# One transfer for A1, x evicted by token halves, and an S5 block's work reordered on TensorE, ScalarE and SyncE

**Profiler page.** One profiled execution on the slowest core, in us unless ns is written; L12 is line 12 of the kernel. 1 busy time (PEld: TensorE's weight loads), 2 busy tenths in 40 slices (PEclk: granted clock), 3 DMA queues, 4 the chain that ended last, 5 costly groups with the idle time before them and its releaser, 6 DMA issues.

```text
span 169.3 us, 2329 instructions; the slowest of 8 cores (166.6 to 169.3 us)
## 1 busy us (share of the span) xinstructions
PE 158.3 (93%) x826; PEld 128.3 (76%) x826; DVE 92.9 (55%) x270; ACT 70.8 (42%) x153; POOL 44.0 (26%) x71
## 2 busy tenths in 40 slices
PE   3959999999996999999999999999999999999990
PEld 3946436588425999984998998888899999999960
DVE  2983798989485786996597267232131116312043
ACT  3454606777108574643364493421134422322300
POOL 2450296200500673453045330000000391000011
PEclk9995988888887588888888888888888888888886
DMA  3999999999999900970400000000000001100003
GB/s 56 264 268 377 335 312 352 314 293 323 353 314 366 243 33 14 304 238 6 123 1 4 0 0 0 0 0 4 0 0 0 0 4 62 62 2 0 0 0 124
DMA packets 6395, 21.80 MB, mean 129 GB/s; under 512 B 624, under 2 KB 2416, under 8 KB 4720
## 3 DMA queue, kind: packets, MB, share of 16 engines
q1 hardware_dynamic: 6240, 21.53, 40.4%
q10 hardware_dynamic: 144, 0.13, 0.2%
HBM read 20.61 MB, written 1.05 MB: 128 GB/s over the span
## 4 chain that ended last, share of the span: by engine, by line
PE 88%; DMA 5%; DVE 2%; SPq 1%; ACT 1%; issue 1%; ACTq 0%
PE bank L715 11%; PE bank L716 10%; PE bank L720 10%; PE bank L529 10%; PE bank L530 10%; PE bank L531 10%; PE bank L554 5%; DMA mod_w<-h_mod 5%; PE bank L676 5%; PE bank L545 5%; PE bank L538 3%; PE bank L598 3%; PE bank L564 1%; PE bank L684 1%; PE bank L667 1%; SPq L359 1%
## 5 line engine op out<-in xcount | busy, mean ns | idle before, releaser
L954 DVE TENSOR_TENSOR h_lo<-bank,h_hi 128x256 fp32r<-128x256 f32 (+1 forms) x30 | 13.2, 441 | 54.7 <-ACT h_hi L781 54.7
L715 PE MATMUL bank<-u_hi,w_hi 128*128 128x256 f32 (+1 forms) x120 | 36.1, 326 | 1.6 <-ACT u_hi L787 1.6
L716 PE MATMUL bank<-u_hi,w_lo 128*128 128x256 f32 (+1 forms) x120 | 35.2, 318 | 0.0
L433 POOL TENSOR_TENSOR w_lo<-w_raw,w_hi 128x512 fp32r<-128x512 f32 x16 | 22.6, 1421 | 46.7 <-ACT w_hi L781 35.3
L715 PEld LDWEIGHTS bank<-u_hi,w_hi 128*128 128x128 f32 x120 | 27.0, 225 | 3.5 <-issue 2.2
L716 PEld LDWEIGHTS bank<-u_hi,w_lo 128*128 128x128 f32 x120 | 26.9, 224 | 1.6 <-issue 0.3
L529 PE MATMUL bank<-w_hi,h_hi 128*128 128x512 f32 x64 | 27.9, 435 | 0.2 <-DVE h_lo L954 0.2
L530 PE MATMUL bank<-w_lo,h_hi 128*128 128x512 f32 x64 | 27.8, 435 | 0.0
L531 PE MATMUL bank<-w_hi,h_lo 128*128 128x512 f32 x64 | 27.7, 433 | 0.0
L781 ACT ACTIVATE h_hi<-bank 128x256 fp32r<-128x256 f32 (+1 forms) x30 | 12.0, 399 | 34.1 <-PE bank L531 34.0
L910 ACT ACTIVATE bank<-bank,small 128x256 f32<-128x256 f32 (+1 forms) x30 | 13.9, 462 | 28.8 <-PE bank L720 28.1
(11 more groups left out here) (167 smaller groups left out, 195.2 us busy)
## 6 DMA issues: line engine op xcount, KB each, us to landing
w_raw<-h_w SPq DMA_DIRECT2D x7, 1024.0 KB, 18.9
mod_w<-h_mod SPq DMA_DIRECT2D x6, 1024.0 KB, 20.2
prefix<-h_prefix SPq DMA_DIRECT2D x4, 256.0 KB, 4.7
mod_w<-h_mod SPq DMA_DIRECT2D x2, 512.0 KB, 9.3
x<-h_x SPq DMA_DIRECT2D x4, 256.0 KB, 10.4
w_raw<-h_w SPq DMA_DIRECT2D x2, 512.0 KB, 24.0
b_raw<-h_b SPq DMA_DIRECT2D x1, 512.0 KB, 10.5
c_nat<-h_c SPq DMA_DIRECT2D x1, 512.0 KB, 16.5
```

Of the source, the lines that this page charges most:

```text
L433: return nc.gpsimd.tensor_tensor(o, a, b, ALU.subtract)
L715: nc.tensor.matmul(hidden(step), w1_hi[g][:, k, part], u_hi[:, k, tokens(step)], start=(j == 0), stop=False)
L716: nc.tensor.matmul(hidden(step), w1_lo[g][:, k, part], u_hi[:, k, tokens(step)], start=False, stop=False)
L954: return nc.vector.tensor_tensor(o, a, b, op)
```

**Timings so far.**

| what | before |
| --- | --- |
| time, median of 2 runs | 170.81 us (170.63 to 171.0) |
| profiled execution, its own time | 171.14 us |
| span of its slowest core | 169.3 us (cores: 166.6 to 169.3) |
| TensorE busy | 158.3 us (93% of the span) |
| VectorE busy | 92.9 us (55%) |
| ScalarE busy | 70.8 us (42%) |
| GpSimd busy | 44.0 us (26%) |
| share of TensorE in the chain that ended last | 88% |
| TensorE's waits by the profile | small 2.9 us, A1 weights 2.0 us, u_hi 1.6 us, others 0.4 us |
| granted TensorE clock, mean by core | 0.817 to 0.839 |

**Reference program.**

```python
mod = t @ Wm + bm
shift_a, scale_a, gate_a, shift_ff, scale_ff, gate_ff = jnp.split(mod, 6, axis=-1)
y_mod = _ln(y) * (1 + scale_a[:, None]) + shift_a[:, None]
a_y = _s5(y_mod, ...)         # Bu = u @ B_bar; scan over time; 2 Re(C x) + D_diag * u
y = y + gate_a[:, None] * a_y
scale_c, shift_c = jnp.split(t @ Wc + bc, 2, axis=-1)
y_norm = _ln(y) * (1 + scale_c[:, None]) + shift_c[:, None]
y_mod = y_norm * (1 + scale_ff[:, None]) + shift_ff[:, None]
h = jax.nn.gelu(y_mod @ W1 + b1)
ff_y = h @ W2 + b2
return y + gate_ff[:, None] * ff_y
```

**Patch.**

- A1's weights come in one transfer of 1 MB where they came in two of 512 KB, in the same layout as the other modulations; the prefix tiles that VectorE normalises are turned ahead of the A1 rows, and the prefix's B products go by chunk of k, both parts of a chunk together, the first of them ahead of the second A1 turn. The warm-up transposes are 56 where they were 50.
- VectorE normalises x's first two tiles and ScalarE the last two. The turned x lies in four banks by token half, and ScalarE evicts four 128x256 pieces for the first half, copies the gate row, and evicts four for the second half.
- The two products by SPAN_S of the far half of the prefix table move from VectorE to ScalarE.
- The first half's C products go tile by tile, and the last two chunks of the second half's B product move from behind the C products to behind the feed-forward modulations.
- The feed-forward modulation rows are turned ahead of y.
- The high parts of steps 0 and 1 both go ahead of the low parts of steps 0 and 1.
- The gate row: before, ScalarE scaled the unit matrix to four diagonal blocks, TensorE multiplied ones by them, and ScalarE copied the result; now SyncE stores the gate column to DRAM and loads it broadcast to 128 partitions.

```diff
@@ -274,14 +272,14 @@
...
         C_BANK = 6
-        BEFORE_DATA = 50
+        BEFORE_DATA = 56
         A1_BANKS, S1_BANKS, GATE_BANKS = ((0, 1), (2, 3)), (6, 7), (6, 7)
-        PRE_ON_VECTOR = X_ON_VECTOR = range(TILES // 2, TILES)
+        PRE_ON_VECTOR, X_ON_VECTOR, X_ON_SCALAR = range(HTILES, TILES), range(HTILES), range(HTILES, TILES)
         FF_ROW_BANK, FF_COL_BANK = 0, 1
...
-        def x_bank(k):
-
-            return bank[k]
+        def x_turned_chunk(h, k):
+
+            return bank[2 * h + k // 2][:, (k % 2) * HTOK:(k % 2 + 1) * HTOK]
...
@@ -328,12 +326,10 @@
...
-        FF_BANK = 2
-
...
         SKIP_SECOND_AT = 2
-        FF_MOD_AT, FF_GATE_AT, GATES_AT = 14, 19, 22
+        FF_MOD_AT, GATES_AT = 14, 22
...
@@ -358,9 +354,7 @@
...
             sp.dma_start(cond[:], cond_in).then_inc(cond_loaded, 16)
-            for n in range(2):
-                part = slice(n * KD * HTOK, (n + 1) * KD * HTOK)
-                sp.dma_start(mod_w[:, A1, part], mod_in[A1, :, part]).then_inc(a1_loaded[n], 16)
+            load_mod(A1)
             sp.dma_start(b_raw[:], b_in).then_inc(b_loaded, 16)
...
@@ -397,6 +391,12 @@
...
                 .then_inc(ff_gate_loaded[1], 16)
+            sp.wait_ge(ff_col_ready, 1)
+            sp.dma_start(gate_row.rearrange("k p -> p k"), params(GF), allow_slow_non_contiguous=True)\
+                .then_inc(ff_col_stored, 16)
+            sp.wait_ge(ff_col_stored, 16)
+            sp.dma_start(ff_row[:], gate_row.rearrange("k p -> (k p)").unsqueeze(0).to_broadcast([P, D]))\
+                .then_inc(ff_row_ready, 16)
             for n, (i, cols) in enumerate(PIECES):
...
@@ -510,7 +510,7 @@
...
-            pool.wait_ge(ff_row_ready, 1)
+            pool.wait_ge(ff_row_ready, 16)
             pool.wait_ge(b2_loaded, 16)
...
@@ -538,19 +538,20 @@
...
-            def pre_b_product(c):
-
-                for k in range(KD):
-                    pe.wait_ge(pre_u_ready, k + 1)
+            def pre_b_products(k):
+
+                pe.wait_ge(pre_u_ready, max(k, 1) + 1)
+                for c in range(2):
                     last = nc.tensor.matmul(bank[PRE_B[c]][:], b_raw[:, k, c], pre_u[:, k],
                                             start=(k == 0), stop=(k == KD - 1))
-                last.then_inc(pre_b_done, 1)
+                    if k == KD - 1:
+                        last.then_inc(pre_b_done, 1)
...
                 for k in ks:
-                    pe.wait_ge(u1_ready, k + 1)
+                    pe.wait_ge(u1_ready, h * KD + max(k, 1) + 1)
                     last = nc.tensor.matmul(bank[OWN_B[h][c]][:, 0:HTOK + extra], b_raw[:, k, c], u1_half(k, h, extra),
...
@@ -567,10 +568,10 @@
...
-                pe.wait_ge(a1_loaded[n], 16)
+                pe.wait_ge(mod_loaded[A1], 16)
                 for k in range(KD):
                     strip = slice(k * STRIP, (k + 1) * STRIP)
-                    at = (n * KD + k) * HTOK
+                    at = k * D + n * HTOK
                     last = nc.tensor.matmul(bank[A1_BANKS[n][0]][strip, 0:HTOK], cond[:, k], mod_w[:, A1, at:at + HTOK],
...
@@ -606,43 +607,42 @@
...
-            def wide_row(dst, done):
-
-                for k in range(KD):
-                    last = nc.tensor.matmul(dst[:, tile(k)], ones[:], diag[:, k], start=True, stop=True)
-                last.then_inc(done, 1)
-
             pe.wait_ge(small_loaded, 16)
...
             pe.wait_ge(cond_loaded, 16)
+            for n, i in enumerate(PRE_ON_VECTOR):
+                pe.wait_ge(pre_late_normed, n + 1)
+                turn(pre_bank, prefix, i, pre_turned)
             a1_rows(0)
-            pe.wait_ge(pre_late_normed, 1)
-            turn(pre_bank, prefix, PRE_ON_VECTOR[0], pre_turned)
-            a1_turn(0)
-            pe.wait_ge(pre_late_normed, 2)
-            turn(pre_bank, prefix, PRE_ON_VECTOR[1], pre_turned)
             pe.wait_ge(pre_normed, 1)
             turn(pre_bank, prefix, 0, pre_turned)
-            a1_rows(1)
+            a1_turn(0)
             pe.wait_ge(pre_normed, 2)
...
                 nc.tensor.transpose(pre_bank(k)[:, tile(1)], prefix[:, 1, tile(k)], unit).then_inc(pre_last_turned, 1)
+            a1_rows(1)
+            pe.wait_ge(b_loaded, 16)
+            pre_b_products(0)
             a1_turn(1)
-            pe.wait_ge(b_loaded, 16)
-            for c in range(2):
-                pre_b_product(c)
+            for k in range(1, KD):
+                pre_b_products(k)
             pe.wait_ge(pre_u_ready, KD)
...
             pe.wait_ge(a1_ready, 2)
-            for i in X_ON_VECTOR:
-                pe.wait_ge(x_late_normed, X_ON_VECTOR.index(i) + 1)
-                turn(x_bank, y, i, x_turned)
+            def turn_x(i):
+                for k in range(KD):
+                    last = nc.tensor.transpose(x_turned_chunk(i // HTILES, k)[:, tile(i % HTILES)], y[:, i, tile(k)], unit)
+                last.then_inc(x_turned, 1)
+
+            for n, i in enumerate(X_ON_VECTOR):
+                pe.wait_ge(x_late_normed, n + 1)
+                turn_x(i)
             pe.wait_ge(s1_rows_copied, 1)
             turn_rows(S1_BANKS[1], s1_cols_turned)
-            for i in range(X_ON_VECTOR.start):
-                pe.wait_ge(x_normed, i + 1)
-                turn(x_bank, y, i, x_turned)
+            for n, i in enumerate(X_ON_SCALAR):
+                pe.wait_ge(x_normed, n + 1)
+                turn_x(i)
             mod_rows(GA, GATE_BANKS[0], gate_rows_done)
...
@@ -667,16 +667,11 @@
...
-            def c_products(h):
-
-                pe.wait_ge(c_ready, 2)
-                for c, ready in enumerate((states_ready, minus_im_ready)):
-                    pe.wait_ge(ready, h + 1)
-                    for i in range(h * HTILES, (h + 1) * HTILES):
-                        last = nc.tensor.matmul(tile_bank(i)[:], z[:, 2 + c, tile(i)], c_gated[:, c], start=False,
-                                                stop=(c == 1))
-                        if c == 1:
-                            last.then_inc(c_done, 1)
+            def c_product(i, c):
+
+                last = nc.tensor.matmul(tile_bank(i)[:], z[:, 2 + c, tile(i)], c_gated[:, c], start=False, stop=(c == 1))
+                if c == 1:
+                    last.then_inc(c_done, 1)
...
@@ -689,34 +684,41 @@
...
             own_b_product(1, 1, range(0, KD // 2))
-            c_products(0)
-            own_b_product(1, 1, range(KD // 2, KD))
+            pe.wait_ge(c_ready, 2)
+            pe.wait_ge(states_ready, 1)
+            for i in range(HTILES):
+                c_product(i, 0)
+                pe.wait_ge(minus_im_ready, 1)
+                c_product(i, 1)
             pe.wait_ge(rotated_in, 1)
             ff_modulations()
+            own_b_product(1, 1, range(KD // 2, KD))
+            ff_turn()
             for i in range(HTILES):
                 turn_y(i)
-            ff_turn()
...
-            def w1_product(step):
+            def w1_high(step):
                 first, end, f = SCHEDULE[step]
...
                     pe.wait_ge(w1_split, f + 1)
-
-                of_half = end // HTILES - 1
                 for j, k in enumerate((*ACT_CHUNKS, *DVE_CHUNKS)):
...
                         of_engine = u2_hi_done if k in ACT_CHUNKS else u2_late_hi_done
-                        pe.wait_ge(of_engine, of_half * (KD // 2) + j % (KD // 2) + 1)
+                        pe.wait_ge(of_engine, (end // HTILES - 1) * (KD // 2) + j % (KD // 2) + 1)
                     nc.tensor.matmul(hidden(step), w1_hi[g][:, k, part], u_hi[:, k, tokens(step)], start=(j == 0), stop=False)
                     nc.tensor.matmul(hidden(step), w1_lo[g][:, k, part], u_hi[:, k, tokens(step)], start=False, stop=False)
+
+            def w1_low(step):
+                first, end, f = SCHEDULE[step]
+                g, part = f // GROUP, tile(f % GROUP)
                 for j, k in enumerate((*DVE_CHUNKS, *ACT_CHUNKS)):
                     if step in (0, ALONE):
-                        pe.wait_ge(u2_lo_done, of_half * KD + j + 1)
+                        pe.wait_ge(u2_lo_done, (end // HTILES - 1) * KD + j + 1)
                     last = nc.tensor.matmul(hidden(step), w1_hi[g][:, k, part], u_lo[:, k, tokens(step)], start=False,
...
@@ -743,25 +745,31 @@
...
-            for step in range(STEPS):
-                w1_product(step)
+            for step in range(LAG):
+                w1_high(step)
+            for step in range(LAG):
+                w1_low(step)
+            for step in range(LAG, STEPS):
+                w1_high(step)
+                w1_low(step)
                 if step >= LAG:
...
                 if step == C_SECOND_AT:
-                    c_products(1)
+                    pe.wait_ge(states_ready, HALVES)
+                    for i in range(HTILES, TILES):
+                        c_product(i, 0)
+                    pe.wait_ge(minus_im_ready, HALVES)
+                    for i in range(HTILES, TILES):
+                        c_product(i, 1)
```

(59 more changed lines are left out.)

**Outcome.** New time over old: 1.095, so slower.

| what | before | after |
| --- | --- | --- |
| time, median | 170.79 us (10 runs, 170.39 to 172.15) | 187.17 us (11 runs, 186.46 to 188.0) |
| ratio | | 1.095, 95% interval 1.092 to 1.098 |
| span of the slowest profiled core | 169.3 us | 186.2 us |
| TensorE busy | 158.3 us (93%) | 158.2 us (85%) |
| TensorE waits for h_lo | 0.2 us | 15.0 us |

The kernel became 9.5% slower, 16.4 us. TensorE works as long as before; it stands idle for 17 us more.

The account below looks back on a forecast made before the run. TensorE, busy 158.3 of 169.3 us, was taken to bound the kernel. Gains of 1.0 + 1.0 + 0.4 + 0.3 - 0.8 + 0.5 = 2.4 us gave 168.4 us, expected between 166.9 and 170.4.

Parts of the forecast that it names:

- gate store and gate load: Gate row's way through DRAM, with the moved table products: claimed to lie off TensorE's path, given no time in the sum.
- worst case: Slower side, 174.5 us: clock low and bank wait whole, prefix products 2 us later, gates 3 us late; chance 0.03.
- wide row: Gate row's product on TensorE: holds 1.06 us of the chain and leaves TensorE, 1.0 us gained.
- The front: Kernel start and first B group: prefix tiles turned before A1 rows gain 0.3 us, x by halves about 0.4 us.
- evicting x by halves: First B group, spread over 2.57 us where the next two take 4.39: about 0.4 us gained.
- The turned rows ahead of y: Before the first feed-forward matmul: VectorE derives parameters while y is turned, so the 1.64 us wait shrinks by about 1.0.
- High parts first: At step 2: first hidden block finishes late, GELU and h_lo hold its bank, a new wait of about 0.8 us.
- The clock: From 54 to 60 us, averaging 0.63: a shorter wait may spare the drop, up to 1.4 us, counted as 0.5.

**Why the prediction was wrong.**

**The main cause.** The kernel is 16.4 us slower since the gate column goes to DRAM as 512 single elements of 4 bytes that lie side by side. The DMA engines were through with their packets within 0.5 us, but the completion came 17.8 us after SyncE began to wait for it, and the broadcast load took 5.7 us more: 24 us from column to row, where ScalarE and TensorE had needed 7.5 (column at 126.5, row at 134.0 us). The row came at 152.4 us, GpSimd's bias rows needed it, VectorE's first gate needed those, and the h_lo behind that gate in VectorE's program was what TensorE waited 13.9 us for. With this part alone put into the kernel before, the ratio was 1.12; with it alone taken back from the changed kernel, the ratio fell to 1.014; with the store made of four runs of 512 bytes, through the same DRAM and the same load, store and load took 5.2 us and the long wait was gone. Why the completion of such a store takes so long stays open.

**The step that failed.** The prediction said that gate store and gate load lie off TensorE's path, and gave them no time in the sum; in its worst case they came 3 us late. No row was behind that. The profile before had the other side of the account: the row was ready at 134.0 us, GpSimd needed about 6 us from it, and the first gate ran at 140.30, 0.1 us after GpSimd was done. From there the slack can be counted in the trace of the changed kernel. TensorE wanted the h_lo at 146.4 us; the gate ahead of it and the h_lo itself take 1.75 us, GpSimd's rows 6.1. So the row had to be there by 138.5 us, 10 us after the column at 128.4. The way through ScalarE and TensorE took 7.5 us and the store of four runs with its load 5.2, both within it; the store of single elements with its load took 24, and the 14 us over are the wait. The trace before had no store of single elements with a stride, from which the 24 could have been read; the flag in the diff that allows a slow non-contiguous transfer was the only sign.

Without this step the forecast would still have missed. With the gate row on TensorE again and all else changed, the kernel took 156.88 us where the kernel before took 154.95, both at a granted clock near 0.99: 1.9 us slower. Added to 170.8 us that makes 172.7 us, and 171.7 with the 1.06 us of the wide row taken off; both are estimates, and both lie above the range of 166.9 to 170.4 us. So the next step failed too. (The worst case of 174.5 us is not the sum of its terms: 170.8 less 1.0, 1.0 and 0.4 gained, with 0.8, 2 and 3 lost, makes 174.2.)

**The front: wrong in sign.** Forecast were 0.3 us gained at the start and 0.4 us from evicting x by halves. The start gained nothing: the products of the prefix begin at 17.62 us and not at 18.17 on the slowest cores, but that core of the kernel before had just been at a clock of 0.75; on six of its cores they begin at 16.4 to 17.0 us, and in the kernel after at 16.9 to 17.9. The first own B group spreads over 2.40 us, not 2.57, on every core, so 0.2 us were gained. And the reordering put the second A1 turn behind a pair of products on TensorE's queue, so that VectorE waited 2.99 us for it (2.27 and 1.04 before) in the middle of work that x's normalisation stands behind. That made x 1.9 us late on the slowest core, and TensorE waited 1.76 us for it. With the turn put back ahead of the products and the gate row on TensorE, the cores at a clock of 0.993 or more spanned 151.4 us by median; with the gate row alone put back they spanned 153.8, and in the kernel before 151.8. So the order of two calls cost 2.4 us, and what all the rest of the change gave, at one clock, is 0.4 us, where the prediction without its 1.0 for the wide row had 1.4. The time of that kernel with all eight cores at the higher clock was not measured.

**The turned rows ahead of y: right.** Forecast was that the wait of 1.64 us for u_hi shrinks by 1.0; it shrank by 0.83, to 0.81.

**The wide row: right.** Forecast was 1.0 us; between steps 18 and 20 the kernel after gained 1.06 us on the one before.

**High parts first: right.** Forecast was a new wait of 0.8 us at step 2; it is 0.88 us.

**The clock: right in place, empty in sum.** Forecast was that the shorter wait may spare the dip; from 54 to 60 us the clock is 0.81 where it was 0.63, and none of the eight cores dips there, where six did. But behind the x wait it averaged 0.58 from 30 to 34 us, where it was 0.81, and behind the long wait 0.50 from 160 to 166 us; the latter cost about 2.5 us (1.3 in step 25 and 1.15 in step 26). A wait on TensorE can cost more than its length: with the gate row alone put back, all eight cores waited 1.9 to 2.0 us for x; three kept a clock of 1.00 and spanned 153.4 to 153.9 us, five fell to 0.67 to 0.94 from 30 to 34 us and spanned 154.1 to 155.1.

**What to carry to other kernels.**

Ask of every store how long its runs in DRAM are: turn a column into rows on chip before it is stored, here one transpose and one small copy, or keep it on chip. A path is "off the critical one" only with its slack in hand: follow it to the first engine that works in order and count what stands behind it there. When work is moved back on a saturated engine's queue, look for the other engine that waits for it in the middle of its own program. And before two slowest cores are compared, look whether one of them had a dip of its own.

**What the runs showed of the hardware.**

- A store of 2 KB to DRAM as 512 neighbouring 4-byte elements, done by eight cores at about the same time, took 7.9 to 18.2 us to complete in the changed kernel. In a run of seven transfers one after another it took 9.9 to 20.4 us; 512 elements 512 bytes apart took 1.9 to 2.4 us on the four cores on which the dense store just before had taken 12 us or more, and 9.0 to 10.5 on the other four; 128 runs of 16 bytes took 1.4 to 1.9 us; four runs of 512 bytes, issued right behind a load of 512 KB, 3.0 to 5.2 us. In the changed kernel with its store made of four such runs, these took 1.2 us.
- When such a store completed early, the transfer behind it took longer. A dense store and the load behind it took 23.3 to 24.8 us together on every core of the run of seven transfers, whether the store had 9.9 or 20.4 of them, and 21.5 to 24.1 us in the changed kernel.
- The Trainium skill, page "DMA: Bandwidth & Descriptors", section "Specifications", has transfers under 512 bytes done by read-modify-write. No run here shows a read-modify-write; the slow 4-byte stores side by side would fit one, while the 16-byte runs at 1.44 us and the spaced elements at 2.3 us show that being under that size did not by itself make a store slow here.
- Even a quiet broadcast load of 2 KB to 128 partitions took 3.1 to 3.9 us.
